# Pairs of chunks in the convolution of v, two MLP banks in turn and shifted tap planes in a two-layer vision kernel

### What does this kernel compute?

```python
qkv = conv2d(conv2d(x1, w_qkv), w_dw, padding=1, groups=3 * c)   # depthwise 3x3
q, k, v = jnp.split(qkv, 3, axis=1)
...
out = jnp.einsum('bhcd,bhdn->bhcn', attn, v).reshape(b, c, h, w)
out = conv2d(out, w_proj)                 # attn and w_proj are one 192 x 192 matrix mt here
x2 = x1 + out
y = layernorm(x3, g2, b2)                 # x3: x2 with the channels last
y = gelu(y @ w_fc1.T + b_fc1)             # 192 -> 384
y = gelu(y @ w_fc2.T + b_fc2)             # 384 -> 192
gate = jax.nn.sigmoid(conv2d(y4, w_sa, b_sa, padding=1))   # 192 -> 1 channel, 3x3
x4 = x3 + y * gate
```

### Which lines change?

v's first 128 channels go to 128 lanes with 8 rows, two chunks, at once; the other 64 channels go to 64 lanes for the first chunk of the pair and 64 for the second, so a pair takes 18 instructions, 9 over 1,024 elements and 9 over 512. Half of them are issued in each chunk's turn, one pair ahead. The MLP has two PSUM banks in place of three, and TensorE's order in a turn is another. The gate's taps are no longer summed over the two halves of the channels: each half has output rows of its own (0 to 8 and 32 to 40), both are copied and stored, and the next stage, which sums over lanes anyway, adds 18 rows. Each plane is stored with its row's shift, so that the next stage reads all with one DMA in place of three. SyncE's loop over the chunks is adapted to it and left out below.

```diff
 PLANE = (HH + 2) * (WW + 2)
+PLANE_STEP = PLANE + WW + 2
+PLANE_FROM = 2 * (WW + 2) + 2
+PLANES_SIZE = 128 * 2400
 LN_EPS = 1e-5
 DMA = 16
...
-        VTAPS, IN_DMAS = 18, 3
+        VTAPS, RAW_DMAS, MT_DMAS = 18, 3, 4
+        TAP_ROWS, TAP_DMAS = 32, 6
...
         consts = sb("consts", [P, 2])
-        zeros = sb("zeros", [9 * PLANE // 1300, 1300])
-        mt = sb("mt", [P, 2, C])
+        zeros = sb("zeros", [LO, PLANES_SIZE // LO])
+        mt_lo = sb("mt_lo", [LO, C])
+        mt_hi = sb("mt_hi", [2 * HI, C])
         x1 = [sb(f"x1{p}", [P, 2, NPX]) for p in range(2)]
-        wdw = sb("wdw", [P, 6, 9])
-        raw = [sb(f"raw{p}", [P, 2, ROWS + 2, WW + 2]) for p in range(2)]
-        v = [sb(f"v{p}", [P, 2, ROWS, WW]) for p in range(2)]
+        wv = sb("wv", [LO, 2, 9])
+        raw_lo = [sb(f"raw_lo{p}", [LO, 2 * ROWS + 2, WW + 2]) for p in range(2)]
+        raw_hi = [sb(f"raw_hi{p}", [2 * HI, ROWS + 2, WW + 2]) for p in range(2)]
+        v_lo = [sb(f"v_lo{p}", [LO, 2 * ROWS, WW]) for p in range(2)]
+        v_hi = [sb(f"v_hi{p}", [2 * HI, ROWS, WW]) for p in range(2)]
         x2 = [sb(f"x2{p}", [P, 2, NPX]) for p in range(2)]
         xn = [sb(f"xn{p}", [P, 2, NPX]) for p in range(2)]
...
-        taps = [sb(f"taps{p}", [9, NPX]) for p in range(2)]
+        taps = [sb(f"taps{p}", [2 * TAP_ROWS, NPX]) for p in range(2)]
...
-        acc_ps = [ps(f"acc_ps{h}", [P, ROWS, WW]) for h in range(2)]
-        mlp_ps = [ps(f"mlp_ps{i}", [128, NPX]) for i in range(3)]
-        y_ps = mlp_ps[0][0:P, :]
-        h_ps = [mlp_ps[1], mlp_ps[2], mlp_ps[1]]
-        taps_ps = mlp_ps[2][0:9, :]
+        acc_lo = ps("acc_lo", [LO, 2 * ROWS, WW])
+        acc_hi = ps("acc_hi", [2 * HI, ROWS, WW])
+        mlp_ps = [ps(f"mlp_ps{i}", [128, NPX]) for i in range(2)]
+        y_ps = [mlp_ps[h][0:P, :] for h in range(2)]
+        h_ps = [mlp_ps[1], mlp_ps[0], mlp_ps[0]]
+        taps_ps = mlp_ps[1][0:2 * TAP_ROWS, :]
...
+            def load_raw(m, waits=True):
+                if waits:
+                    sp.wait_ge(conv_seq, (m - 1) * VTAPS)
+                channels = d["v"][0].rearrange("c (r w) -> c r w", w=WW)
+                first = 2 * ROWS * m
+                sp.dma_start(raw_lo[m % 2][:, :, 1:WW + 1],
+                             channels[0:LO, first:first + 2 * ROWS + 2]).then_inc(raw_loaded[m % 2], DMA)
+                for g in range(2):
+                    top = first + g * ROWS
+                    sp.dma_start(raw_hi[m % 2][HI * g:HI * (g + 1), :, 1:WW + 1],
+                                 channels[LO:C, top:top + ROWS + 2]).then_inc(raw_loaded[m % 2], DMA)
...
+            def store_taps(s):
+                sp.wait_ge(taps_copied, s + 1)
                 for h in range(2):
...
+                    for dy in range(3):
+                        first = (9 * h + 3 * dy) * PLANE_STEP + PLANE_FROM - dy * (WW + 2)
+                        own = d["planes"][0, first:first + 3 * (PLANE_STEP - 1)].rearrange("(t n) -> t n", t=3)
+                        inside = own[:, (s * ROWS + 1) * (WW + 2):(s * ROWS + 1 + ROWS) * (WW + 2)].rearrange("t (r c) -> t r c", c=WW + 2)
+                        row = TAP_ROWS * h + 3 * dy
+                        sp.dma_start(inside[:, :, 1:WW + 1],
+                                     taps[s % 2][row:row + 3].rearrange("t (r w) -> t r w", w=WW)).then_inc(taps_stored[s % 2], DMA)
...
+            low, high = d["mt"][0, :, 0], d["mt"][0, :, 1]
+            sp.dma_start(mt_lo[0:P], low).then_inc(mt_loaded, DMA)
+            sp.dma_start(mt_lo[P:LO], high[0:LO - P]).then_inc(mt_loaded, DMA)
+            for g in range(2):
+                sp.dma_start(mt_hi[HI * g:HI * (g + 1)], high[LO - P:P]).then_inc(mt_loaded, DMA)
+            load_x1(0, waits=False)
+            load_x1(1, waits=False)
+            load_raw(1, waits=False)
+            sp.dma_start(d["planes"][0].rearrange("(p n) -> p n", p=LO), zeros[:]).then_inc(border_zero, DMA)
+            sp.wait_ge(border_zero, DMA)
...
...
             def step(k):
                 if k.back(1).is_real:
                     sum_squares(k.back(1))
-                if k.back(2).is_real:
-                    split_hid_low(k.back(2), 0)
+                for t in range(2):
+                    if k.back(2).is_real:
+                        split_hid_low(k.back(2), t)
                 if k.is_real:
                     sum_x2(k)
-                for t in (1, 2):
-                    if k.back(2).is_real:
-                        split_hid_low(k.back(2), t)
+                if k.back(2).is_real:
+                    split_hid_low(k.back(2), 2)
                 if k.back(1).is_real:
...
...
                 r = stat_ps[:].unsqueeze(1).broadcast_to([P, 2, NPX])
                 nc.vector.tensor_tensor(xg[k.p][:], xn[k.p][:], r, ALU.mult).then_inc(xg_done, 1)
-            def conv(k, lo, hi):
-                if not k.is_real:
+            def conv(m, lo, hi):
+                if m >= CHUNKS // 2:
                     return
-                for t in range(lo, hi):
-                    dy, dx = TAPS[t]
-                    for h in range(2):
-                        window = raw[k.p][:, h, dy:dy + ROWS, dx:dx + WW]
-                        w = wdw[:, 4 + h, t:t + 1]
-                        if k.q or t:
-                            dve.wait_ge(conv_seq, k.q * VTAPS + 2 * (t - 1) + h + 1)
-                        if t == 0:
-                            dve.wait_ge(xv_loaded[k.p], (k.pairs + 1) * IN_DMAS * DMA)
-                            ins = nc.vector.tensor_scalar(acc_ps[h][:], window, w, None, ALU.mult)
-                        else:
-                            if t == 8 and k.q >= 2:
-                                dve.wait_ge(o_ready, k.q - 1)
-                            ins = nc.vector.scalar_tensor_tensor(v[k.p][:, h] if t == 8 else acc_ps[h][:], window, w,
-                                                                 acc_ps[h][:], ALU.mult, ALU.add)
-                        ins.then_inc(conv_seq, 1)
+                for i in range(lo, hi):
+                    (dy, dx), t, high = TAPS[i // 2], i // 2, i % 2
+                    raw, acc, v = ((raw_lo, acc_lo, v_lo), (raw_hi, acc_hi, v_hi))[high]
+                    window = raw[m % 2][:, dy:dy + (ROWS if high else 2 * ROWS), dx:dx + WW]
+                    w = wv[:, high, t:t + 1]
+                    if m or t:
+                        dve.wait_ge(conv_seq, m * VTAPS + i - 1)
+                    if t == 0:
+                        dve.wait_ge(raw_loaded[m % 2], (m // 2 + 1) * RAW_DMAS * DMA)
+                        ins = nc.vector.tensor_scalar(acc[:], window, w, None, ALU.mult)
+                    else:
+                        if t == 8 and m >= 2:
+                            dve.wait_ge(o_ready, 2 * m - 2)
+                        ins = nc.vector.scalar_tensor_tensor(v[m % 2][:] if t == 8 else acc[:], window, w,
+                                                             acc[:], ALU.mult, ALU.add)
+                    ins.then_inc(conv_seq, 1)
             def copy_taps(k):
                 dve.wait_ge(taps_ready, k.q + 1)
-                dve.wait_ge(taps_stored[k.p], k.pairs * DMA)
+                dve.wait_ge(taps_stored[k.p], k.pairs * TAP_DMAS * DMA)
                 nc.vector.tensor_copy(taps[k.p][:], taps_ps).then_inc(taps_copied, 1)
             def step(k):
+                ahead, half = k.q // 2 + 1, k.q % 2 * (VTAPS // 2)
                 if k.is_first:
-                    conv(k, 0, 9)
+                    conv(0, 0, VTAPS)
+                if k.back(5).is_real:
+                    copy_taps(k.back(5))
                 if k.back(1).is_real:
                     center(k.back(1))
-                if k.back(5).is_real:
-                    copy_taps(k.back(5))
-                conv(k.back(-1), 0, 4)
+                conv(ahead, half, half + 8)
                 if k.is_real:
                     add_x1(k)
-                conv(k.back(-1), 4, 6)
                 if k.back(1).is_real:
                     normalize(k.back(1))
-                conv(k.back(-1), 6, 9)
+                conv(ahead, half + 8, half + 9)
             turns(dve, step)
...
...
                 if not k.is_first:
                     act.wait_ge(taps_ready, k.q - 1)
                 act.wait_ge(y_ready, k.q * 2 + h + 1)
-                nc.scalar.activation(y[k.p][:, h], y_ps, ACT.Gelu, bias=b2[:, h:h + 1]).then_inc(y_gelu, 1)
+                nc.scalar.activation(y[k.p][:, h], y_ps[h], ACT.Gelu, bias=b2[:, h:h + 1]).then_inc(y_gelu, 1)
             def step(k):
                 late, old, now = k.back(3), k.back(2), k.back(1)
...
                     gelu_y(late, 0)
                 if old.is_real:
                     gelu_h(old, 0)
+                    gelu_h(old, 1)
                 if now.is_real:
                     deviation(now)
                     nc.scalar.preload_act_table_set("gelu_and_others")
-                if old.is_real:
-                    gelu_h(old, 1)
```

(146 more changed lines are left out.)

5 lines of the change are left out of this document (2 added, 3 removed).

### Where does the old version spend its time?

How to read it: one execution, slowest core, us unless ns; L and a number is a source line. 1 busy time by engine, 2 the same in 40 slices (tenths; PEclk the granted TensorE clock), 3 DMA queues, 4 the chain that set the end, 5 groups by cost and what they waited for, 6 DMA issues and landing times. The chain is left out here.

```text
span 3134.5 us, 33043 instructions; the slowest of 8 cores (3122.0 to 3134.5 us)
## 1 busy us (share of the span) xinstructions
PE 2506.5 (80%) x7872; PEld 1160.6 (37%) x7872; DVE 2752.3 (88%) x3240; ACT 2407.0 (77%) x3384; POOL 2301.4 (73%) x1573
## 2 busy tenths in 40 slices
PE   6999998379999996887774888877788777777868
PEld 3544454244544552222221222333213344444322
DVE  5899998699999953999995998999889899999968
ACT  4999998156666664998885889888788899999833
POOL 5899998145455554898984676799759999999953
PEclk9999999589999997998885999999989899999989
DMA  3222221234434424564434561000731233332247
GB/s 104 68 76 76 76 76 46 62 83 112 108 99 115 102 63 108 150 172 138 123 97 97 76 70 45 13 15 14 178 98 40 77 88 89 88 90 69 73 126 215
DMA packets 208991, 283.13 MB, mean 90 GB/s; under 512 B 46237, under 2 KB 96029, under 8 KB 206658
## 3 DMA queue, kind: packets, MB, share of 16 engines
q1 hardware_dynamic: 208802, 281.01, 34.7%
HBM read 175.33 MB, written 105.61 MB: 90 GB/s over the span
## 5 line engine op out<-in xcount | busy, mean ns | idle before, releaser
L2222 POOL TENSOR_TENSOR d_hc<-d_h,d_hc 128x512 f32<-128x512 f32 (+2 forms) x384 | 625.0, 1630 | 143.9 <-DVE d_h L2285 109.6
L2285 DVE TENSOR_TENSOR_SCAN d_h<-d_da,d_h,d_b_ps 128x512 f32<-128x512 f32 x495 | 610.9, 1267 | 10.9 <-issue 4.2
L2498 PE MATMUL d_y_ps<-d_hc,d_ident 128*128 128x256 f32 (+1 forms) x1280 | 492.1, 511 | 73.7 <-POOL d_hc L2222 72.9
L2353 ACT ACTIVATE d_da<-d_dt,d_zero,d_a 128x512 f32<-128x512 f32 x512 | 382.3, 804 | 0.4
L299 POOL TENSOR_TENSOR a_qk<-a_qk,a_prod 128x512 f32<-128x512 f32 x264 | 336.3, 1274 | 51.7 <-ACT a_prod L530 32.6
L2267 DVE TENSOR_TENSOR d_b_ps<-d_b_ps,d_du 128x1024 f32<-128x1024 f32 (+1 forms) x272 | 311.6, 1146 | 29.2 <-POOL d_du L2197 16.6
L2498 PEld LDWEIGHTS d_y_ps<-d_hc,d_ident 128*128 128x128 f32 x1280 | 244.0, 205 | 229.7 <-issue 132.3
L956 POOL TENSOR_TENSOR b_hid_low<-b_hid,b_hid_high 128x512 fp32r<-128x512 f32 x96 | 122.5, 1276 | 263.6 <-ACT b_hid L1075 263.5
L349 DVE SCALAR_TENSOR_TENSOR a_acc_ps<-a_raw,a_wdw,a_acc_ps 128x512 f32<-128x512 f32 x462 | 309.6, 746 | 0.0
L644 PE MATMUL a_qkv_ps<-a_x,a_wqkv 96*128 96x512 f32 (+1 forms) x640 | 307.7, 605 | 0.1
L1036 DVE SCALAR_TENSOR_TENSOR b_acc_ps<-b_raw,b_wdw,b_acc_ps 96x512 f32<-96x512 f32 x448 | 302.5, 740 | 0.0
(11 more groups left out here) (235 smaller groups left out, 5519.7 us busy)
## 6 DMA issues: line engine op xcount, KB each, us to landing
d_bt<-dts_turned SPq DMA_DIRECT2D x64, 512.0 KB, 5.0
b_raw<-v SPq DMA_DIRECT2D x64, 288.0 KB, 6.0
a_x_in<-in_x SPq DMA_DIRECT2D x32, 384.0 KB, 3.7
x<-a_x SPq DMA_DIRECT2D x32, 384.0 KB, 3.0
v<-a_v_raw SPq DMA_DIRECT2D x32, 384.0 KB, 4.2
b_x<-x SPq DMA_DIRECT2D x32, 384.0 KB, 5.1
x<-b_x SPq DMA_DIRECT2D x32, 384.0 KB, 3.1
y<-b_y SPq DMA_DIRECT2D x32, 384.0 KB, 3.0
```

The lines of the kernel that those rows point to most:

```text
L2222: nc.gpsimd.tensor_tensor(c, states, c, ALU.mult).then_inc(hc_ready, 1)
L2285: nc.vector.tensor_tensor_scan(x.run(h[x.p][:, n]), x.run(da_of(x, n)), x.run(bt_of(x)[:, n - x.by_dve] if by_pool else b_ps[:, n]), initi ...
L2353: nc.scalar.activation(da_of(x, n), dt[x.n % DT_DEPTH][:], ACT.Exp, scale=a[:, x.tile, o:o + 1], bias=zero[:, 0:1]).then_inc(da_ready, 1)
L2498: last = nc.tensor.matmul(out, ident[:], hc_of(x)[:, state], start=(state == 0 and not (x.o and x.columns)), stop=(state == STATES - 1))
```

### What were the times without the change?

| | before |
|---|---|
| median of 3 runs | 3139.51 us |
| the profiled execution's own time | 3136.28 us |
| its span, slowest core | 3134.5 us |
| VectorE (DVE) busy | 2752.3 us, 88% |
| TensorE (PE) busy | 2506.5 us, 80% |
| ScalarE (ACT) busy | 2407.0 us, 77% |
| GpSimd (POOL) busy | 2301.4 us, 73% |
| first and last convolution instruction of the changed stage | 599.28 us, 1134.9 us |
| first instruction of the next stage on VectorE | 1199.90 us |

### What was expected?

VectorE was taken to bound the stage before, TensorE after, at 15.3 us a chunk. Steady chunks 39 us and drain 3, less 6 to 8 at the first chunk, gave 35 us: 3,104 us, range 3,083 to 3,122.

### What happened to the run time?

Run time went down by 1.4%.

The kernel became faster by 1.4%: the ratio of after to before is 0.9856, with a 95% interval of 0.9819 to 0.9893, about 45 us. The undisturbed executions, two of four, took 3088.22 and 3097.38 us against 3136.24 to 3139.51 us before; the plain median of after, 3160.57 us, holds two executions in which a die ran at a lower clock, so it isn't used. The time forecast was 3,104 us, the range 3,083 to 3,122 us.

The account below looks back on a forecast made before the run.

Parts of the forecast that it names:

- VectorE bounds the stage, at 95 of 100 us busy: Attention and MLP stage before the change: VectorE busy 95.02 of 100 us, 16.8 us a chunk, taken to set the pace.
- The shorter convolution frees VectorE by 3.6 us for a chunk: Convolution on VectorE: a pair of chunks costs 16.9 us instead of 24.2, so 3.6 of 16.0 busy us go per chunk.
- TensorE bounds it after, at 15.3 us for a chunk: Attention and MLP stage after: TensorE's split-precision matmuls, 8.4 us, and plain fp32 records, 6.9 us, set a chunk's time.
- The overlap of the two halves' taps: Gate's tap sums on TensorE, in separate output rows: if they overlap, up to 0.85 us per chunk, 25 us in all, extra.
- 39 us from 26 steady chunks, 3 from the drain: Attention and MLP stage: 1.5 us gained on each of 26 steady chunks, 39 us, and perhaps 3 more in the drain.
- 6 to 8 us back at the first chunk: Stage's start: a whole pair is convolved first, 16.9 for 12.1 us, and the zeros buffer is larger, losing 6 to 8 us.
- The next stage should hardly move: Stage after attention and MLP: fewer loads of taps, hardly any change in time expected.
- The cycle through the two banks: MLP's PSUM banks: each chunk waiting 2.5 us for a gelu to free its bank would take 17.8 us, the kernel 3,170.
- each of TensorE's inputs has a microsecond or more of slack: TensorE's new order with two banks in turn: every input seems ready a microsecond or more before it is needed.

### Why the time was forecast well and the cause was not

**The main cause.** A steady chunk went from 16.93 to 15.35 us because TensorE no longer waits in each turn, and that is the work of the new order, with the shorter convolution as a second condition. Before, fc2's first half, attention and fc1's first part on TensorE, then ScalarE's unbroken work up to the last gelu of the hidden layer, then GpSimd's low part, which the next fc2 waits for, made a closed chain of 16.9 us, the time of a steady chunk. VectorE is not in it, and making its convolution shorter by itself left the chunk at 16.93 us. In the new order GpSimd's low part ends ahead of the fc2 that needs it, because the taps, the mean and half of attention lie in between. Then VectorE with its old convolution would set the pace, at about 16.0 us; the shorter one takes it out of the way, and a chunk takes 15.35 us, in which TensorE is busy for 100 of 100 us. Of the 1.58 us some 0.9 belong to the first step and 0.7 to the second, by an estimate from a run with nearly the old convolution in the new order, told below. The timeline of the kernel after, core 2, GpSimd's low part and the fc2 that it feeds:

```profile
854.06 1.27 POOL L961 TENSOR_TENSOR b_hid_low<-b_hid,b_hid_high 128x512 fp32r<-128x512 f32 x1 [2.22 <-ACT b_hid L1080]
...
856.45 0.48 PE L1200 MATMUL b_mlp_ps<-b_hid_high,b_w_high 128*96 128x512 f32 x1
```

The low part is ready at 855.33 us and fc2 starts at 856.45, with no idle time marked. Before, the same two instructions had TensorE waiting 1.14 us.

**Step by step.**

- *VectorE bounds the stage, at 95 of 100 us busy*: wrong, and this is the step that failed: the closed chain through TensorE, ScalarE and GpSimd set the pace. With a third of the convolution left out and the old order kept, VectorE was busy 72 of 100 us and a chunk took the same 16.93 us; the kernel gained 8 us. With one gelu moved behind another in the old order, and no work saved, a chunk took 16.45 us and the kernel 17 us less. The sign was in the old trace: VectorE idled 0.84 us in each turn, waiting for ScalarE, and TensorE waited for GpSimd.
- *The shorter convolution frees VectorE by 3.6 us for a chunk*: right in size (a pair's convolution took 16.64 us, forecast 16.9; the 1.21 us for 1,024 elements was another operation's duration over 96 lanes, and the convolution's instructions over 128 lanes follow each other by 1.19 us), and worth little by itself. With nearly the old convolution put back into the new kernel (35 of a pair's 36 instructions) the chunks took 16.03 us with all 18 of theirs and 15.32 us with 17, and the kernel 3115.55 us, a ratio of 0.9939 to before. So the rest of the change without the shorter convolution gives 19 us, less convolution alone 8 us (with a third of it left out), and both together 45 us: either bound, once lifted, leaves the other. The 19 us are low for the order, as convolving pairs with the old instructions brings the first x2 15 us later than before.
- *TensorE bounds it after, at 15.3 us for a chunk*: right, 15.35 us, but that the size came out so well is luck, as the sum lacked two terms that nearly cancel. The overlap of the two halves' taps, held for a mere chance, happens on every chunk: the four records take 0.98 us where the sum had 4 x 0.43 = 1.7, and with both halves in the same output rows a chunk took 16.23 us, 0.88 us more. On the other side stood going between matmuls over 128 and over 64 lanes in attention, 0.70 us in two places of a turn: with all of them over 128 lanes a chunk took 14.82 us, 0.53 us less, as the taps then waited 0.16 us longer for their gelu. Smaller pauses, such as 0.94 us for the mean behind the taps where two records follow by 0.43 us each, make up the rest. The Trainium skill, on the page "TensorEngine Tiling (Array Packing)" under "Key Properties", says that different tiles can run matmuls in parallel and that a change of the tiling mode drains the engine; both runs agree, with 0.88 us of the chunk for the first and 0.35 us at each of two places for the second.
- *39 us from 26 steady chunks, 3 from the drain*: 40.6 and 3.9 us on core 1.
- *6 to 8 us back at the first chunk*: 6.9 us, right.
- Not counted: the five turns after the first x2, 10.8 us faster. With less convolution in the old order they took 80.3 us against 84.9 before, with nearly the old convolution in the new order 82.4, with both new 74.1. There too both together give more than each by itself.
- Not counted: 3.2 us lost between the last copy of taps and the next stage's first gate. Each chunk's taps go out in 6 stores in place of one, and the last 12 took SyncE 4.62 us to issue, where the last 2 were through in 2.93 us. That the stores are the whole of it wasn't tried, and over the eight cores the difference ranges from 0.3 us gained to 3.7 us lost.
- *The next stage should hardly move*: right, 412.4 against 412.7 us for its 32 gates, so the single load of 18 shifted rows in place of three loads brought nothing there.
- The cycle through the two banks, the way to a slower kernel, didn't appear. That each of TensorE's inputs has a microsecond or more of slack was wrong, though it cost nothing here: on core 2 the gelu that frees the bank for fc1's second part ends at 844.22 us and that part starts at 844.66, and the gelu that the taps read ends at 852.29 and they start at 852.55.

In sum 45 us were measured and 35 forecast. The 10 us are in the main the first turns; the slip about the old bound cost nothing, since the new bound was summed by itself and a chunk's old time was counted from the trace. It would have cost much on a change to one half alone: for less convolution in the old order the same reckoning gives the 39 us of the steady chunks, 3 of the drain and 4 of a shorter first chunk, and the run gave 8.

What stays open: which part of the new order does most (attention cut in two and moved behind fc1, the two gelus in a row, or the banks) wasn't tried apart. The runs with the taps in the same rows and with attention over 128 lanes are one execution each.

### What carries over to other kernels?

An engine that is busy 95% of the time and still waits 0.8 us in every turn for another is not proven to be the bound: follow one turn back from wait to wait until it meets itself, and see whether the engine is in it. Such a closed chain is made shorter by putting independent work between a result and its use, and a swap of two instructions on one engine tests it cheaply. When a bound is lifted, reckon the next one from its own sum, with what changes of tile shape cost a full TensorE.

### What did the runs show of the hardware?

- Two fp32 matmuls with 32 output rows each, in rows 0 to 31 and 32 to 63, overlapped: four records in 0.98 us against 1.84 us in the same rows.
- Going from matmuls over 128 lanes to 64 and back cost 0.35 us at each of two places in a turn; the same product over 128 lanes, half of its weights zero, was quicker and made a chunk 0.53 us shorter.
- On VectorE two instructions over 512 elements, one in lanes 0 to 63 and one in lanes 64 to 127, took 1.56 us, two over all 128 lanes 1.33 us: the overlap of about 0.1 us between neighbours is gone. The Trainium skill, on the page "VectorE: DVE Perf Modes" under "Two Vector instructions with no wait between them", has as a model that an instruction is held until all earlier ones have finished, where its input or output starts in another quadrant of 32 lanes than the last one in the same memory; the trace agrees, with 0.78 us from start to start where an instruction lasts 0.76 us.
- An instruction on VectorE over 1,024 elements in 128 lanes, accumulating in PSUM, took 1.19 us from start to start and one over 512 took 0.66 us, so two chunks in one instruction save 0.13 us.
